# Moving the read-out of three of eight scan steps from VectorE to GpSimd in a two-layer Mamba, mixture and butterfly network

## The chip, the cores and the metric

The kernel runs on one core of one Trainium2 chip. The metric is device time in microseconds, of one launch. The names of the engines in the profile are PE (TensorE matmul), PEld (TensorE weight load), DVE (VectorE), ACT (ScalarE), POOL (GpSimd) and SP (SyncE, which only issues DMAs here).

## The reference

Eight sequences of 512 tokens with 256 features go through four blocks, each followed by a residual (`x + block(x)`) and a layer norm: a Mamba block, a top-1 mixture of eight experts, a second Mamba block, and a feed-forward block with butterfly matrices. Only the two Mamba blocks are touched. Their core, with 512 channels `d` and 16 states `n`, is

```python
dA  = exp(delta[..., None] * A)                      # A = -exp(A_log)
dBu = delta[..., None] * B_var[:, :, None, :] * u[..., None]
def step(h, inp):                                    # over the 512 tokens
    da, dbu, c = inp
    h = da * h + dbu
    y = einsum('bdn,bn->bd', h, c)
    return (h, y)
y = y + u * D
out = (y * silu(z)) @ out_proj_w.T
```

All data is fp32.

## The kernel before

**Tiling.** Each Mamba block walks over B = 8 sequences (`b`, or `g = lay*8 + b` counted over both layers). A sequence has 32 steps (`STEPS`): 4 chunks of 128 channels (`c`) by 8 pairs of states (`j`, `PAIRS = 8`), so step s is chunk s // 8 and pair s % 8. A step handles [128 channels, 2 states, 512 tokens], 1024 elements for each partition.

**A step on the engines.** GpSimd makes the input term `dbu = du * B` into one of four SBUF slots (`input_terms`, L460). ScalarE writes the decays `exp(delta*A)` into one of two PSUM slots `ring` (`decays`, L627 and L629). VectorE scans: `h = decay*h + dbu`, written over the decays in PSUM (`scan`, L1098), and multiplies h by C into one of two SBUF slots `prod` (`read_out`, L1108). TensorE adds the two states of `prod` into the PSUM bank `y` of the chunk through an identity matrix (`state_sum`, L862), after it has opened the chunk with the skip term (L860).

**The waits between them.** `input_terms` of step s waits until the scan of s-4 is done (`scan_done`). `decays` of s waits until the product of s-2 is made. `scan` waits for its decays and its input term, `read_out` for its scan and for the sum of s-2 (`y_summed`), `state_sum` for its product. When a chunk is summed, VectorE multiplies it by the gate (`gate`, L1115, one step into the next chunk). Each engine executes in program order; a wait holds all that stands behind it.

**The next sequence's preparation** is laced between the steps of the present one, at step numbers written out in `PE_AT`, `ACT_AT`, `DVE_AT`, `POOL_AT`. It has transposes (`pre_T`), the input projection (`pre_X`), three convolution taps a chunk on VectorE (`conv`, L1088), a SiLU, the small projections (`pre_xdbl`, `pre_dt`), the softplus on ScalarE (`pre_delta`, with its last part on GpSimd, `add_tail`, L442), the gate's projection (`gate_Z`, L836) and its way out of PSUM (`take_z`, L615). The previous sequence's output projection (`project`, L846), residual, statistics and norm (`norm_power` on GpSimd, L430 to L435) are laced in too. On GpSimd `chunk_du` (L450) comes ahead of the first step of each chunk. `gate_Z` of chunks 2 and 3 reuses the PSUM banks of chunks 0 and 1, so it waits for `take_z` of those.

**B and C rows.** SP spreads the rows of B and C of the next sequence over all partitions, one DMA of 1 MB for each pair (`spread_state_rows`, L287). Each waits until the last use of the pair in the present sequence (`prod_made`).

Of the kernel before, what the change touches and what calls it, by code (L numbers as in the profile page):

```python
# [5 lines left out]
ALU = mybir.AluOpType  # L6
# [10 lines left out]
def build(nc, hbm, out):  # L17
    P = 128
# [22 lines left out]
    with ctx:  # L41
# [38 lines left out]

        PAIRS = N // 2
        STEPS = C * PAIRS
        DBU = 4
        with ExitStack() as own:
            def sb1(name, shape, dt=FP32):
                return own.enter_context(nc.sbuf_tensor(name, shape, dt))
# [101 lines left out]
        prod_made, y_summed, y_free = sem("prod_made"), sem("y_summed"), sem("y_free")  # L188
# [49 lines left out]
        W_DMAS = 9  # L238
        FOLDS = 5

        PE_AT = dict(out=(1, 2, 3, 4), T=(5, 7), X=(8, 8, 10, 11), xdbl=16, dt=(18, 18, 19, 19), Z=(23, 24, 25, 26))
        ACT_AT = dict(xT=(7, 9), u_init=(10, 11, 13, 14), norm=18, u=17, xdbl=19, delta=21, z=(27, 28, 29, 30), zs=31)
        DVE_AT = dict(gate=0, res=(4, 6), stats=7, conv=(10, 11, 13, 14))
        POOL_AT = dict(norm=16, delta=27)

        block = ctx.enter_context(nc.Block())

# [10 lines left out]
        def _(sp):  # L260
# [29 lines left out]
            def state_rows(lay):  # L290
                for b in range(B):
                    g = lay * B + b
                    store_state_rows(g)
                    for j in range(PAIRS):
                        if b:
                            sp.wait_ge(prod_made, STEPS * g - PAIRS + j + 1)
                        spread_state_rows(g, j)

            def batch_rows(p):
# [43 lines left out]
                             yt[:, s, :, :]).then_inc(y_stored[s], 16)  # L343

            def experts():
                sp.wait_ge(prod_made, STEPS * B)
                for dst, src in (
                    (gate_w[:, :, :], hbm["gate_w"].rearrange("(k p) e -> p k e", p=P)),
                    (gate_b[:, 0, :], hbm["gate_b"].broadcast_to([P, E])),
                ):  # L350
                    sp.dma_start(dst, src).then_inc(gate_loaded, 16)
                load_gate_rows()
                for dst, src in (
                    (far_w[:, 0, :, :, :], hbm["up_w"][NEAR:STAGES, :, :].rearrange("s (q p) w -> p s q w", p=P)),
                    (far_w[:, 1, :, :, :], hbm["down_w"][NEAR:STAGES, :, :].rearrange("s (q p) w -> p s q w", p=P)),
                    (va[:, :, 0:D], hbm["w_con"].rearrange("(f p) d -> p f d", p=P)),
                    (up_b[:, :], hbm["up_bias"]),
                ):
                    sp.dma_start(dst, src).then_inc(far_loaded, 16)
                sp.dma_start(w_exp[:, :, :], hbm["w_exp"].rearrange("(f p) d -> p f d", p=P)).then_inc(dense_loaded, 16)  # L360
                load_weights(1)
                sp.wait_ge(routed, 1)
                load_expert(0, 0, True)
                load_expert(1, 1, True)
                sp.wait_ge(scattered, 16 * NT)
                load_rows(0, 0)
                load_rows(1, 1)
                with sp.Fori(1, TILES // 2) as h:
                    for s in range(2):
                        load_tile(2 * h + s, s)  # L370
                        store_tile(2 * h + s - 2, s)
                load_tile(TILES - 1, 0)
                for j in (TILES - 3, TILES - 2, TILES - 1):
                    store_tile(j, j % 2)
                sp.wait_ge(down_folded, 1)
                sp.dma_start(down_dense, bf_m[:, :, :].rearrange("p a f -> p (a f)")).then_inc(dense_stored, 16)
                sp.wait_ge(up_folded, 1)
                sp.dma_start(up_dense, bf_t[:, :, :].rearrange("p a f -> p (a f)")).then_inc(dense_stored, 16)

            def last_layer():  # L380
                sp.wait_ge(prod_made, 2 * STEPS * B)
# [29 lines left out]
        def _(pool):  # L411
# [42 lines left out]
            def input_terms(g, s):  # L454

                c, j = divmod(s, PAIRS)
                if c == 0:
                    pool.wait_ge(bc_loaded[j], 16 * (g + 1))
                ge(pool, scan_done, STEPS * g + s - DBU + 1)
                nc.gpsimd.tensor_tensor(out=dbu[:, s % DBU, :, :], in0=du[:, c:c + 1, :].broadcast_to([P, 2, L]),  # L460
                                        in1=rows_bc[:, 2 * j:2 * j + 2, 0, :], op=ALU.mult).then_inc(dbu_made, 1)

            def mamba(lay):
                add_tail(lay * B)
                for b in range(B):
                    g = b + lay * B
                    for s in range(STEPS):
                        if b and s == POOL_AT["norm"]:
                            norm_power(g - 1 + lay * B, True)
                        if b < B - 1 and s == POOL_AT["delta"]:  # L470
                            add_tail(g + 1)
                        if s % PAIRS == 0:
                            chunk_du(g, s // PAIRS)
                        input_terms(g, s)
                norm_power(2 * lay * B + B - 1)

            def experts():
# [95 lines left out]
        def _(act):  # L573
# [215 lines left out]
        def _(pe):  # L789
# [62 lines left out]
            def state_sum(g, s):  # L852

                c, j = divmod(s, PAIRS)
                pe.wait_ge(prod_made, STEPS * g + s + 1)
                if j == 0:
                    ge(pe, y_free, C * g + c - 1)
                    pe.wait_ge(skip_made, C * (g // B + 1))
                    pe.wait_ge(u_ready, g + 1)
                    nc.tensor.matmul(y[:, c % 2, :], skip[:, c, :], half(u, g)[:, c, :], start=True, stop=False)  # L860
                for i in range(2):
                    m = nc.tensor.matmul(y[:, c % 2, :], ident[:, :], prod[:, s % 2, i, :],  # L862
                                         start=False, stop=(j == PAIRS - 1 and i == 1))
                m.then_inc(y_summed, 1)

            def mamba(lay):
# [214 lines left out]
        def _(dve):  # L1081
# [11 lines left out]
            def scan(g, s):  # L1093

                dve.wait_ge(dA_ready, STEPS * g + s + 1)
                dve.wait_ge(dbu_made, STEPS * g + s + 1)
                h = flat(ring[:, s % 2, :, :])
                nc.vector.tensor_tensor_scan(out=h, data0=h, data1=flat(dbu[:, s % DBU, :, :]), initial=0.0,  # L1098
                                             op0=ALU.mult, op1=ALU.add).then_inc(scan_done, 1)

            def read_out(g, s):
# [5 lines left out]
                ge(dve, y_summed, STEPS * g + s - 1)  # L1107
                nc.vector.tensor_tensor(out=prod[:, s % 2, :, :], in0=ring[:, s % 2, :, :],  # L1108
                                        in1=rows_bc[:, 2 * j:2 * j + 2, 1, :], op=ALU.mult).then_inc(prod_made, 1)

            def gate(g, c):
# [32 lines left out]
            def mamba(lay):  # L1144
# [12 lines left out]
                for b in range(B):  # L1157
                    g = b + lay * B
                    for s in range(STEPS):
                        scan(g, s)  # L1160
                        read_out(g, s)
                        if s % PAIRS == DVE_AT["gate"]:
                            if s:
# [246 lines left out]
```

## Time and profile before

| | us |
|---|---|
| median of 3 runs | 2953.61 (2948.73 to 2958.37) |
| profiled execution, its own time | 2953.89 |
| its span, first to last instruction | 2952.1 |
| granted TensorE clock, mean | 0.91 |

The two Mamba blocks take 1053.7 us (from the first scan at 60.01 us to the last gate product at 1113.75 us) and 1052.0 us (1650.34 to 2702.34). Between and behind them stand the mixture and the feed-forward block. Read the profile by sequence: one sequence is 32 steps, and each of its engines repeats the same pattern.

### The profile page before, as it was taken

The page shows a single profiled execution, that of the slowest core. Times are in us where ns is not written, and L with a number is a line of the kernel's source. Part 1 is how long each engine was busy: PE and PEld are TensorE (multiplying, and loading weights), DVE is VectorE, ACT ScalarE, POOL GpSimd, SP SyncE. Part 2 cuts the span into 40 slices and gives each one's busy share as a digit, 9 for nine tenths or more (in the row PEclk, how much of TensorE's full clock was granted, in tenths as well). Part 3 has the DMA queues.
Part 4 walks back from the last instruction along what each step waited for, and adds up shares of the span by engine and source line. Part 5 has one row for each costly group of instructions (what it writes and reads, how often), then busy time and mean ns, then how long its engine had stood idle before and what let it go on. Part 6 is the DMA issues. An engine that isn't in the chain of part 4 may idle for free.

```text
span 2952.1 us, 21200 instructions
## 1 busy us (share of the span) xinstructions
PE 2220.4 (75%) x6232; PEld 1148.7 (39%) x6232; DVE 2151.1 (73%) x1791; ACT 1328.8 (45%) x2392; POOL 1604.0 (54%) x893
## 2 busy tenths in 40 slices
PE   4876777777777756499995577777776777767998
PEld 1332323232332326388882223233332323223665
DVE  3988989898988993100025889898988989896222
ACT  4555454646455441122233454646555454643221
POOL 3665766666665761783004766666665766663000
PEclk7998999999998996699997789889999999899999
DMA  7020302203030304586643211303030312201000
GB/s 277 1 114 1 114 30 86 87 29 115 1 114 1 114 0 140 205 303 219 197 155 105 102 65 51 114 1 115 1 114 2 114 39 76 97 19 54 36 36 22
DMA packets 99455, 255.72 MB, mean 87 GB/s; under 512 B 17041, under 2 KB 68625, under 8 KB 80674
## 3 DMA queue, kind: packets, MB, share of 16 engines
q1 hardware_dynamic: 93122, 227.37, 21.7%
q0 software_dynamic: 6240, 27.27, 2.5%
q8 instruction: 40, 0.66, 0.1%
q14 instruction: 53, 0.43, 0.0%
HBM read 222.63 MB, written 23.59 MB: 83 GB/s over the span
## 4 chain that ended last, share of the span: by engine, by line
PE 39%; DVE 36%; issue 13%; ACT 8%; POOL 2%; DMA 1%; DVEq 0%; PEld 0%; SPq 0%; POOLq 0%; PEldq 0%; ACTq 0%
DVE ring L1098 25%; PE y L862 11%; PE pj L981 5%; DVE prod L1108 5%; PE pj L1060 4%; DVE u L1088 3%; PE ring L968 3%; PE y L968 3%; PE y L860 2%; ACT ring L629 2%; PE ring L1047 2%; PE y L1047 2%; PE pj L836 2%; PE pj L818 2%; PE pj L827 1%
## 5 line engine op out<-in xcount | busy, mean ns | idle before, releaser
L460 POOL TENSOR_TENSOR dbu<-du,rows_bc 128x1024 f32<-128x1024 f32 x512 | 1205.0, 2358 | 704.0 <-DVE ring L1098 698.9
L862 PE MATMUL y<-prod,ident 128*128 128x512 f32 x2048 | 1077.6, 656 | 463.1 <-DVE prod L1108 461.9
L1098 DVE TENSOR_TENSOR_SCAN ring<-ring,dbu 128x1024 f32<-128x1024 f32 x512 | 1171.4, 2288 | 152.0 <-ACT ring L629 116.5
L862 PEld LDWEIGHTS y<-prod,ident 128*128 128x128 f32 x2048 | 387.7, 203 | 1082.4 <-DVE prod L1108 706.1
L629 ACT ACTIVATE ring<-delta,a_neg 128x512 f32<-128x512 f32 (+1 forms) x1024 | 657.7, 673 | 0.6
L1108 DVE TENSOR_TENSOR prod<-ring,rows_bc 128x1024 f32<-128x1024 f32 x512 | 626.6, 1224 | 20.5 <-PE y L862 3.0
L627 ACT ACTIVATE ring<-zero_col 128x1 f32<-128x1 f32 x512 | 87.1, 170 | 881.2 <-DVE prod L1108 864.4
L1263 DVE TENSOR_TENSOR yt<-pj,b 128x512 f32<-128x512 f32 x23 | 15.9, 692 | 330.6 <-PE pj L981 330.6
L860 PE MATMUL y<-u,skip 128*128 128x512 f32 x128 | 81.3, 721 | 132.7 <-DVE prod L1108 132.7
L981 PE MATMUL pj<-w,hid 128*128 128x256 f32 x736 | 162.7, 379 | 0.0
L430 POOL TENSOR_SCALAR ve<-mv 128x4 f32<-128x4 f32 x32 | 7.4, 231 | 277.4 <-DVE mv L1134 276.3
L1088 DVE SCALAR_TENSOR_TENSOR u<-pj,conv_w,u 128x511 f32<-128x511 f32 (+2 forms) x192 | 143.0, 746 | 15.4 <-ACT u L584 10.9
L513 POOL DMA_INDIRECT prod<-y_sorted,dest x32 | 32.3, 1009 | 219.7 <-DMA y_sorted<-yt 210.9
L981 PEld LDWEIGHTS pj<-w,hid 128*128 128x128 f32 x736 | 138.1, 190 | 17.9
L811 PE MATMUL pj<-xT,w_in 128*128 128x512 f32 x256 | 128.2, 636 | 15.9 <-DVE u L1088 14.0
L1341 DVE TENSOR_TENSOR x<-x,pj 128x512 f32 x16 | 11.0, 688 | 160.3 <-PE pj L1060 160.3
L846 PE MATMUL pj<-w_out,yz 128*128 128x256 f32 x512 | 120.2, 379 | 1.6 <-DVE yz L1115 1.6
L836 PE MATMUL pj<-xT,w_in 128*128 128x512 f32 x256 | 120.5, 593 | 0.0
L717 ACT ACTIVATE hid<-ring,b 128x256 f32<-128x256 f32 x92 | 38.6, 471 | 168.9 <-PE ring L968 168.9
L846 PEld LDWEIGHTS pj<-w_out,yz 128*128 128x128 f32 x512 | 97.1, 190 | 40.2 <-issue 26.8
L1060 PE MATMUL pj<-f_down,f_hid 128*128 128x256 f32 x512 | 111.8, 379 | 0.0
L442 POOL TENSOR_TENSOR delta<-delta,yz 128x512 f32<-128x512 f32 x64 | 79.2, 1272 | 49.7 <-ACT yz L610 49.7
(147 smaller groups left out, 2167.3 us busy)
## 6 DMA issues: line engine op xcount, KB each, us to landing
rows_bc<-xdbl_scratch SPq DMA_DIRECT2D x128, 1024.0 KB, 4.7
w<-in_W SPq DMA_DIRECT2D x46, 1024.0 KB, 5.7
bf_w<-in_up_w POOLq DMA_DIRECT2D x7, 1024.0 KB, 6.5
bf_w<-in_down_w POOLq DMA_DIRECT2D x7, 1024.0 KB, 7.0
x_sorted<-zero_row SPq DMA_DIRECT2D x1, 5888.0 KB, 28.7
xg<-x_sorted SPq DMA_DIRECT2D x23, 256.0 KB, 5.8
y_sorted<-yt SPq DMA_DIRECT2D x23, 256.0 KB, 5.9
g_rows<-x SPq DMA_DIRECT2D x8, 512.0 KB, 3.0
```

The lines of the kernel that those rows point to most:

```text
L460: nc.gpsimd.tensor_tensor(out=dbu[:, s % DBU, :, :], in0=du[:, c:c + 1, :].broadcast_to([P, 2, L]), in1=rows_bc[:, 2 * j:2 * j + 2, 0, :], ...
L629: a = nc.scalar.activation(ring[:, s % 2, i, i:L], half(delta, g)[:, c, i:L], ACT.Exp, scale=a_neg[:, c, 2 * j + i:2 * j + i + 1])
L836: i = nc.tensor.matmul(pj[:, c % 2, :], w_in[:, k, DI + c * P:DI + (c + 1) * P], xT[:, k, :], start=(k == 0), stop=(k == K - 1))
L846: m = nc.tensor.matmul(pj[:, i // 2, (i % 2) * D:(i % 2 + 1) * D], half(yz, g)[:, c, i * P:(i + 1) * P], w_out[:, c, :], start=(c == 0), s ...
L860: nc.tensor.matmul(y[:, c % 2, :], skip[:, c, :], half(u, g)[:, c, :], start=True, stop=False)
L862: m = nc.tensor.matmul(y[:, c % 2, :], ident[:, :], prod[:, s % 2, i, :], start=False, stop=(j == PAIRS - 1 and i == 1))
L968: m = nc.tensor.matmul(banks[2 + f // 2][:, (f % 2) * TS:(f % 2 + 1) * TS], w1[:, s, k, f * P:(f + 1) * P], xgT[:, k, :], start=(k == 0), ...
L981: m = nc.tensor.matmul(banks[6 + s][:, r * D:(r + 1) * D], hid[:, f, r * P:(r + 1) * P], w2[:, s, f, :], start=(f == 0), stop=(f == FB - 1))
L1060: m = nc.tensor.matmul(banks[6 + i // 2][:, (i % 2) * D:(i % 2 + 1) * D], f_hid[:, f, i * P:(i + 1) * P], f_down[:, f, :], start=(f == 0), ...
L1088: nc.vector.scalar_tensor_tensor(out=half(u, g)[:, c, k:L], in0=pj[:, c % 2, 0:L - k], scalar=conv_w[:, c, PAD - k:PAD - k + 1], in1=half( ...
L1098: nc.vector.tensor_tensor_scan(out=h, data0=h, data1=flat(dbu[:, s % DBU, :, :]), initial=0.0, op0=ALU.mult, op1=ALU.add).then_inc(scan_do ...
L1108: nc.vector.tensor_tensor(out=prod[:, s % 2, :, :], in0=ring[:, s % 2, :, :], in1=rows_bc[:, 2 * j:2 * j + 2, 1, :], op=ALU.mult).then_inc ...
```

## The change

In pairs 0, 2 and 5 of every eight (`POOL_READ`), VectorE's scan writes h over its input term in SBUF and not over the decays in PSUM. VectorE does no read-out of such a step. GpSimd multiplies h by C in place, in the same SBUF slot, right behind the input term six steps on (`read_out(t)` with t = s - (DBU-1)). TensorE sums this slot directly. It takes these sums late: `sums_at(s)` puts the sum of such a step q behind that of step q+3, or at the chunk's last step (`SUM_AFTER = 3`). Within a chunk the order is 1, 3, 0, 4, 2, 6, 7, 5.

The input terms have seven slots. The term of step t reuses the slot of t-7: it waits for that scan where VectorE read it out (`scan_done`, from PSUM), and for that sum where GpSimd did (`y_summed`). The decays of s wait for the scan of s-2 where that scan left PSUM, and for its product elsewhere. The numbers in `PE_AT`, `ACT_AT`, `DVE_AT` and `POOL_AT` move by zero to two steps, and the gate product comes at s % 8 == 1. The loads of B and C rows wait for the last use of their pair on whichever engine has it; two later stages wait for `y_summed` where they waited for `prod_made`.

```diff
-        DBU = 4
+        DBU = 7
+        POOL_READ = (0, 2, 5)
+        SUM_AFTER = 3
...
+        def sums_at(s):
+            first = s - s % PAIRS
+            late = [q for q in range(first, first + PAIRS)
+                    if by_pool(q) and min(q + SUM_AFTER, first + PAIRS - 1) == s]
+            return ([] if by_pool(s) else [s]) + late
...
-        PE_AT = dict(out=(1, 2, 3, 4), T=(5, 7), X=(8, 8, 10, 11), xdbl=16, dt=(18, 18, 19, 19), Z=(23, 24, 25, 26))
-        ACT_AT = dict(xT=(7, 9), u_init=(10, 11, 13, 14), norm=18, u=17, xdbl=19, delta=21, z=(27, 28, 29, 30), zs=31)
-        DVE_AT = dict(gate=0, res=(4, 6), stats=7, conv=(10, 11, 13, 14))
-        POOL_AT = dict(norm=16, delta=27)
+        PE_AT = dict(out=(2, 3, 4, 5), T=(6, 8), X=(9, 9, 11, 12), xdbl=17, dt=(19, 19, 20, 20), Z=(23, 24, 25, 26))
+        ACT_AT = dict(xT=(8, 10), u_init=(11, 12, 14, 15), norm=19, u=18, xdbl=20, delta=22, z=(29, 30, 31, 31), zs=31)
+        DVE_AT = dict(gate=1, res=(5, 7), stats=8, conv=(11, 12, 14, 15))
+        POOL_AT = dict(norm=17, delta=27)
...
-                ge(pool, scan_done, STEPS * g + s - DBU + 1)
-                nc.gpsimd.tensor_tensor(out=dbu[:, s % DBU, :, :], in0=du[:, c:c + 1, :].broadcast_to([P, 2, L]),
+                t = STEPS * g + s
+                if t >= DBU:
+                    if by_pool(t - DBU):
+                        pool.wait_ge(y_summed, summed(t - DBU))
+                    else:
+                        pool.wait_ge(scan_done, t - DBU + 1)
+                nc.gpsimd.tensor_tensor(out=dbu[:, t % DBU, :, :], in0=du[:, c:c + 1, :].broadcast_to([P, 2, L]),
                                         in1=rows_bc[:, 2 * j:2 * j + 2, 0, :], op=ALU.mult).then_inc(dbu_made, 1)
+            def read_out(t):
+                j = t % PAIRS
+                pool.wait_ge(scan_done, t + 1)
+                h = dbu[:, t % DBU, :, :]
+                nc.gpsimd.tensor_tensor(out=h, in0=h, in1=rows_bc[:, 2 * j:2 * j + 2, 1, :],
+                                        op=ALU.mult).then_inc(pool_prod, 1)
...
                         input_terms(g, s)
+                        t = STEPS * g + s - (DBU - 1)
+                        if t >= STEPS * lay * B and by_pool(t):
+                            read_out(t)
...
-                ge(act, prod_made, STEPS * g + s - 1)
+                t = STEPS * g + s - 2
+                if t >= 0:
+                    if by_pool(t):
+                        act.wait_ge(scan_done, t + 1)
+                    else:
+                        act.wait_ge(prod_made, dve_reads(t))
...
-                        state_sum(g, s)
+                        for q in sums_at(s):
+                            state_sum(g, q)
...
-                nc.vector.tensor_tensor_scan(out=h, data0=h, data1=flat(dbu[:, s % DBU, :, :]), initial=0.0,
+                nc.vector.tensor_tensor_scan(out=term if by_pool(t) else decay, data0=decay, data1=term, initial=0.0,
                                              op0=ALU.mult, op1=ALU.add).then_inc(scan_done, 1)
...
                         scan(g, s)
-                        read_out(g, s)
+                        if not by_pool(s):
+                            read_out(g, s)
```

## Rows read from the trace of the kernel before

**Rows 1.** The page, part 1: busy us, share of the span, instructions.

```profile
PE 2220.4 (75%) x6232; PEld 1148.7 (39%) x6232; DVE 2151.1 (73%) x1791; ACT 1328.8 (45%) x2392; POOL 1604.0 (54%) x893
```

**Rows 2.** The page, part 5: groups; busy, mean ns | idle before, releaser.

```profile
L460 POOL TENSOR_TENSOR dbu<-du,rows_bc 128x1024 f32<-128x1024 f32 x512 | 1205.0, 2358 | 704.0 <-DVE ring L1098 698.9
L1098 DVE TENSOR_TENSOR_SCAN ring<-ring,dbu 128x1024 f32<-128x1024 f32 x512 | 1171.4, 2288 | 152.0 <-ACT ring L629 116.5
```

**Rows 3.** Timeline of DVE at the sequences' borders: start us, us, instruction, idle before.

```profile
60.01 2.30 DVE L1098 TENSOR_TENSOR_SCAN ring<-ring,dbu 128x1024 f32<-128x1024 f32 x1 [31.78 <-POOL dbu L460]
...
193.22 2.30 DVE L1098 TENSOR_TENSOR_SCAN ring<-ring,dbu 128x1024 f32<-128x1024 f32 x1 [0.41 <-ACT ring L629]
...
424.66 2.30 DVE L1098 TENSOR_TENSOR_SCAN ring<-ring,dbu 128x1024 f32<-128x1024 f32 x1 [7.37 <-ACT ring L629]
...
995.47 2.30 DVE L1098 TENSOR_TENSOR_SCAN ring<-ring,dbu 128x1024 f32<-128x1024 f32 x1 [0.42 <-ACT ring L629]
...
1113.75 0.69 DVE L1115 TENSOR_TENSOR yz<-y,yz 128x512 f32<-128x512 f32 x1 [2.08 <-PE y L862]
...
1650.34 2.30 DVE L1098 TENSOR_TENSOR_SCAN ring<-ring,dbu 128x1024 f32<-128x1024 f32 x1 [3.65 <-POOL dbu L460]
...
2702.34 0.69 DVE L1115 TENSOR_TENSOR yz<-y,yz 128x512 f32<-128x512 f32 x1 [2.08 <-PE y L862]
```

**Rows 4.** Timeline of DVE, one chunk's convolution, and one undisturbed step.

```profile
369.62 2.31 DVE L1088 SCALAR_TENSOR_TENSOR u<-pj,conv_w,u 128x511 f32<-128x511 f32 x3
...
402.21 1.22 DVE L1108 TENSOR_TENSOR prod<-ring,rows_bc 128x1024 f32<-128x1024 f32 x1
403.35 2.29 DVE L1098 TENSOR_TENSOR_SCAN ring<-ring,dbu 128x1024 f32<-128x1024 f32 x1
405.68 1.22 DVE L1108 TENSOR_TENSOR prod<-ring,rows_bc 128x1024 f32<-128x1024 f32 x1
```

**Rows 5.** Timeline of POOL: terms back to back, chunk_du, norm_power, add_tail.

```profile
57.57 18.49 POOL L460 TENSOR_TENSOR dbu<-du,rows_bc 128x1024 f32<-128x1024 f32 x8
...
314.28 1.27 POOL L450 TENSOR_TENSOR du<-delta,u 128x512 f32<-128x512 f32 x1
315.63 2.36 POOL L460 TENSOR_TENSOR dbu<-du,rows_bc 128x1024 f32<-128x1024 f32 x1
...
376.66 0.23 POOL L430 TENSOR_SCALAR ve<-mv 128x4 f32<-128x4 f32 x1
...
378.58 1.27 POOL L450 TENSOR_TENSOR du<-delta,u 128x512 f32<-128x512 f32 x1
...
429.34 4.95 POOL L442 TENSOR_TENSOR delta<-delta,yz 128x512 f32<-128x512 f32 x4
```

**Rows 6.** Timeline, all engines, the last product of layer 1 and its sum.

```profile
2699.04 1.22 DVE L1108 TENSOR_TENSOR prod<-ring,rows_bc 128x1024 f32<-128x1024 f32 x1
...
2700.32 1.98 PE L862 MATMUL y<-prod,ident 128*128 128x512 f32 x4 [1.48 <-DVE prod L1108]
```

**Rows 7.** Timeline, the work around gate_Z and take_z.

```profile
410.50 1.28 ACT L629 ACTIVATE ring<-delta,a_neg 128x512 f32<-128x512 f32 x2
...
433.55 1.88 PE L836 MATMUL pj<-xT,w_in 128*128 128x512 f32 x4
...
440.57 0.57 ACT L615 ACTIVATE yz<-pj 128x512 f32<-128x512 f32 x1
```

**Rows 8.** The page, part 6: KB each, us from issue to landing.

```profile
rows_bc<-xdbl_scratch SPq DMA_DIRECT2D x128, 1024.0 KB, 4.7
```

**Rows 9.** Timeline of PE: sums of a step behind idle times of two lengths.

```profile
390.28 3.50 PE L862 MATMUL y<-prod,ident 128*128 128x512 f32 x4 [3.70 <-DVE prod L1108]
...
528.95 1.98 PE L862 MATMUL y<-prod,ident 128*128 128x512 f32 x4 [2.33 <-DVE prod L1108]
```

**Rows 10.** Windows: us; busy PE, PEld, DVE, ACT, POOL; granted clock; DMA share; GB/s.

```profile
390.20:394.00 3.80, 3.50 (x4) 0.96 (x4) 3.73 (x5) 1.39 (x3) 1.20 (x1) 0.55 0.00 0
320.00:324.00 4.00, 2.39 (x5) 0.97 (x6) 3.96 (x4) 3.86 (x5) 2.89 (x2) 1.00 0.86 320
```

More of the change, by code:

```diff
@@ L187, in build @@
         dA_ready, dbu_made, scan_done = sem("dA_ready"), sem("dbu_made"), sem("scan_done")
-        prod_made, y_summed, y_free = sem("prod_made"), sem("y_summed"), sem("y_free")
+        prod_made, pool_prod = sem("prod_made"), sem("pool_prod")
+        y_summed, y_free = sem("y_summed"), sem("y_free")
         out_ps, res_done = sem("out_ps"), sem("res_done")
@@ L239, in build, with by_pool, dve_reads, pool_reads @@
         FOLDS = 5
-        PE_AT = dict(out=(1, 2, 3, 4), T=(5, 7), X=(8, 8, 10, 11), xdbl=16, dt=(18, 18, 19, 19), Z=(23, 24, 25, 26))
-        ACT_AT = dict(xT=(7, 9), u_init=(10, 11, 13, 14), norm=18, u=17, xdbl=19, delta=21, z=(27, 28, 29, 30), zs=31)
-        DVE_AT = dict(gate=0, res=(4, 6), stats=7, conv=(10, 11, 13, 14))
-        POOL_AT = dict(norm=16, delta=27)
+        def by_pool(t):
+            return t % PAIRS in POOL_READ
+        def dve_reads(t):
+            return sum(not by_pool(i) for i in range(t + 1))
+        def pool_reads(t):
+            return sum(by_pool(i) for i in range(t + 1))
+        def sums_at(s):
[3 more added lines that the diff above has]
+            return ([] if by_pool(s) else [s]) + late
+        DVE_READS = [s for s in range(STEPS) if not by_pool(s)]
+        SUM_ORDER = [q for s in range(STEPS) for q in sums_at(s)]
+        def summed(t):
+            return t // STEPS * STEPS + SUM_ORDER.index(t % STEPS) + 1
+        PE_AT = dict(out=(2, 3, 4, 5), T=(6, 8), X=(9, 9, 11, 12), xdbl=17, dt=(19, 19, 20, 20), Z=(23, 24, 25, 26))
+        ACT_AT = dict(xT=(8, 10), u_init=(11, 12, 14, 15), norm=19, u=18, xdbl=20, delta=22, z=(29, 30, 31, 31), zs=31)
+        DVE_AT = dict(gate=1, res=(5, 7), stats=8, conv=(11, 12, 14, 15))
+        POOL_AT = dict(norm=17, delta=27)
         block = ctx.enter_context(nc.Block())
@@ L295, in state_rows @@
                         if b:
-                            sp.wait_ge(prod_made, STEPS * g - PAIRS + j + 1)
+                            last = STEPS * g - PAIRS + j
+                            if by_pool(last):
+                                sp.wait_ge(pool_prod, pool_reads(last))
+                            else:
+                                sp.wait_ge(prod_made, dve_reads(last))
                         spread_state_rows(g, j)
@@ L345, in experts @@
             def experts():
-                sp.wait_ge(prod_made, STEPS * B)
+                sp.wait_ge(y_summed, STEPS * B)
                 for dst, src in (
@@ L380, in last_layer @@
             def last_layer():
-                sp.wait_ge(prod_made, 2 * STEPS * B)
+                sp.wait_ge(y_summed, 2 * STEPS * B)
                 for dst, src in (
@@ L474, in mamba @@
                         input_terms(g, s)
+                        t = STEPS * g + s - (DBU - 1)
+                        if t >= STEPS * lay * B and by_pool(t):
+                            read_out(t)
+                for t in range(STEPS * (lay + 1) * B - DBU + 1, STEPS * (lay + 1) * B):
+                    if by_pool(t):
+                        read_out(t)
                 norm_power(2 * lay * B + B - 1)
@@ L625, in decays @@
                     act.wait_ge(delta_ready, C * g + c + 1)
-                ge(act, prod_made, STEPS * g + s - 1)
+                t = STEPS * g + s - 2
+                if t >= 0:
+                    if by_pool(t):
+                        act.wait_ge(scan_done, t + 1)
+                    else:
+                        act.wait_ge(prod_made, dve_reads(t))
                 nc.scalar.activation(ring[:, s % 2, 1, 0:1], zero_col[:, :], ACT.Copy)
@@ L854, in state_sum @@
                 c, j = divmod(s, PAIRS)
-                pe.wait_ge(prod_made, STEPS * g + s + 1)
-                if j == 0:
+                t = STEPS * g + s
+                order = SUM_ORDER[c * PAIRS:(c + 1) * PAIRS]
+                if by_pool(t):
+                    pe.wait_ge(pool_prod, pool_reads(t))
+                    term = dbu[:, t % DBU, :, :]
+                else:
+                    pe.wait_ge(prod_made, dve_reads(t))
+                    term = prod[:, (dve_reads(t) - 1) % 2, :, :]
+                if s == order[0]:
                     ge(pe, y_free, C * g + c - 1)
@@ L861, in state_sum @@
                 for i in range(2):
-                    m = nc.tensor.matmul(y[:, c % 2, :], ident[:, :], prod[:, s % 2, i, :],
-                                         start=False, stop=(j == PAIRS - 1 and i == 1))
+                    m = nc.tensor.matmul(y[:, c % 2, :], ident[:, :], term[:, i, :],
+                                         start=False, stop=(s == order[-1] and i == 1))
                 m.then_inc(y_summed, 1)
@@ L1096, in scan @@
                 dve.wait_ge(dbu_made, STEPS * g + s + 1)
-                h = flat(ring[:, s % 2, :, :])
-                nc.vector.tensor_tensor_scan(out=h, data0=h, data1=flat(dbu[:, s % DBU, :, :]), initial=0.0,
+                t = STEPS * g + s
+                decay, term = flat(ring[:, s % 2, :, :]), flat(dbu[:, t % DBU, :, :])
+                nc.vector.tensor_tensor_scan(out=term if by_pool(t) else decay, data0=decay, data1=term, initial=0.0,
                                              op0=ALU.mult, op1=ALU.add).then_inc(scan_done, 1)
@@ L1106, in read_out @@
                     dve.wait_ge(bc_loaded[j], 16 * (g + 1))
-                ge(dve, y_summed, STEPS * g + s - 1)
-                nc.vector.tensor_tensor(out=prod[:, s % 2, :, :], in0=ring[:, s % 2, :, :],
+                k = dve_reads(STEPS * g + s) - 1
+                if k >= 2:
+                    dve.wait_ge(y_summed, summed(DVE_READS[(k - 2) % len(DVE_READS)] + (k - 2) // len(DVE_READS) * STEPS))
+                nc.vector.tensor_tensor(out=prod[:, k % 2, :, :], in0=ring[:, s % 2, :, :],
                                         in1=rows_bc[:, 2 * j:2 * j + 2, 1, :], op=ALU.mult).then_inc(prod_made, 1)
@@ L1160, in mamba @@
                         scan(g, s)
-                        read_out(g, s)
+                        if not by_pool(s):
+                            read_out(g, s)
                         if s % PAIRS == DVE_AT["gate"]:
-                            if s:
+                            if s >= PAIRS:
                                 gate(g, s // PAIRS - 1)
```

## Prediction

> **What bounds the kernel now.** I read the page's busy shares first. VectorE is busy 73% of the span and GpSimd 54%, but these are averages over stages with other limits [rows 1]. The groups say more about the Mamba blocks. GpSimd waits 698.9 us for VectorE's scan ahead of its input terms, while VectorE waits 152.0 us ahead of its scans, most of it for ScalarE's decays [rows 2]. So GpSimd is well ahead of VectorE, and VectorE sets the pace. The timeline at the borders gives the pace. In layer 0, sequence 0 starts at 60.01, sequence 1 at 193.22 (133.2 us), sequence 7 at 995.47 (133.7 us each for sequences 1 to 6), and the last gate product comes at 1113.75 (118.3 us, since sequence 7 prepares no next one). Layer 1 takes 1052.0 us [rows 3]. The 133.7 us add up on VectorE. A step is 1.14 us from product to scan and 2.33 us from scan to product, 3.47 us, 32 times 111.0; four convolutions of 2.31 are 9.2 [rows 4]; the waits of 7.37 and 0.4 us for ScalarE's softplus and SiLU are 7.8 [rows 3]; gates, residual and statistics make the rest, some 5.5.
>
> GpSimd's own work in a sequence: eight terms back to back take 18.49 us, of which the last one 2.36, so one every 2.30 us, 32 times 73.6. From chunk_du to the term behind it is 1.35 us, four times 5.4. add_tail is 4.9, norm_power 1.9 (376.66 to 378.58) [rows 5]. That is 85.8 of 133.7 us. There seems to be room for 48 us of other work.
>
> **VectorE's side of the change.** It loses 12 products a sequence. A product with its scan costs 3.47 us; a scan alone should cost 2.2 to 2.3 us from start to start, by its own 2.29. I take 2.25, so 12 times 1.2 is 14.6 us less. No row shows a scan of this size written to SBUF. The product writes as many elements to SBUF in 1.22 us, so the write is not what makes the scan 2.29, and I take no extra; the bounds are nothing and another 2.3 us a scan (27 us a sequence), which would bring VectorE to 148. ScalarE's softplus block is now covered by one step of 3.47 and one of 2.3, not two of 3.47, which lengthens that stall by 1.2. VectorE would need 133.7 - 14.6 + 1.4 = 120.5 us a sequence. If it stayed the bound, this would be a gain.
>
> **GpSimd's side.** It gains 12 multiplies. The nearest row is add_tail, also in place and full in both inputs: four of 512 elements in 4.95 us [rows 5], 2.47 for 1024 with the fixed part twice. I take the term's own 2.30 (2.36 for one alone); the upper bound adds 0.2 each, 2.3 us a sequence. Without waits GpSimd would stand at 85.8 + 27.6 = 113.4 us, below VectorE's 120.5.
>
> But the waits decide. In GpSimd's order, the read-out of t = s - 6 stands right behind the term of s, and the next instruction is the term of s + 1, whose slot is that of s + 1 - 7 = t. It must wait until TensorE has summed exactly the slot that GpSimd has just multiplied. Seven slots don't help: the read-out itself comes so late that no slot is left behind it. What is a product on VectorE today becomes a round trip from GpSimd to TensorE and back, twelve times a sequence, and all later terms are queued behind it on GpSimd. Its price stands in the trace: the last product ends at 2699.04 + 1.22 = 2700.26, its four matmuls begin at 2700.32 and take 1.98 [rows 6], and VectorE's gate, which waits for the sum, begins at 2702.34 [rows 3]. That is 2.08 us with an idle TensorE at full clock. It can't be less than the 1.98 of the matmuls.
>
> So a read-out costs GpSimd 2.36 + 2.08 = 4.44 us, twelve times 53.3. The sequence is 73.6 + 5.4 + 53.3 + 4.9 + 1.9 = 139.2, less 1.9 since norm_power at step 17 runs while the sum of step 10 is awaited: 137.3 us. That is above VectorE's 120.5 and above today's 133.7. VectorE's stalls for ScalarE don't add: it has 17 us of slack. Seven sequences are 961.1. The last, from its first to its last term, takes 31 x 2.30 + 3 x 1.35 + 12 x 4.44 = 128.6, and then two read-outs and a sum, 6.7: 135.4 us, against 118.3. The layer is 1096.5, both are 2193.0, today 2105.7: **+87**.
>
> **What the moved steps add.** TensorE's gate_Z of chunk 2 stands at step 25 and that of chunk 3 at 26, and they wait for take_z, which has moved on ScalarE from 27 and 28 to 29 and 30. Behind them on TensorE stand the sums of 27 and 24, and GpSimd's term of 31 waits for that of 24. Let F be the end of the term of 27. GpSimd's own way is the read-out of 21 with its wait (4.4), terms 28 to 30 (6.9), the read-out of 24 and its sum (4.4): F + 15.8. The other way starts with VectorE's gate, held until the sum of 21 (F + 5.0 with its own 0.6), then scan 26 (2.3), scans and products 27 and 28 (7.0): F + 14.3. Then decays of 1.28 with some 0.2 around, take_z 0.57, gate_Z 1.88 [rows 7], and the two sums, 1.8 each: F + 21.9. That is 6.0 us more, in the 14 sequences that prepare another: **+84**. The bounds are nothing, if VectorE is ahead there, and 8 us, if it is late by one wait of 2.08 more.
>
> The spreading of row pairs 2 and 5 now waits for GpSimd's own last read-out of them, and the term that needs the new rows is 2.08 + 2.30 = 4.4 us behind. Issue to landing is 4.7 us [rows 8], some 5.1 with the wait: 0.7 us twice, 14 sequences, **+20** (bounds 0 and, with transfers queued behind one another, 60).
>
> **TensorE's clock.** TensorE now sits in GpSimd's loop, and it idles until a read-out comes. Between two read-outs GpSimd spends 9 to 11 us; filled with TensorE's other work of 1.9 us pieces this leaves some 3 us idle ahead of eight of the twelve late sums, by my placing. A sum behind 3.70 us of idle time took 3.50 us, one behind 2.33 us took 1.98 [rows 9]. In the first stretch the granted clock was 0.55, so mostly the lower of the two levels, 1.2 GHz; in a stretch of ordinary steps it was 1.00 [rows 10]. Three microseconds lie between the two rows. I take three of the eight at 1.3 us more (a little under the 1.5 between the two rows, since the idle time is shorter), 3.9 us a sequence: **+62**. The bounds are 0 and eight at 1.8 (1.5 by the rows and some that last on), 14.4 us a sequence, +230. The Trainium skill (TensorE: Matmul & The Clock Gate, Part 1) says that an array that has been idle goes to 1.2 GHz and returns to 2.4 GHz after it has been kept busy; the trace agrees with its 0.55. Taken strictly for all eight, that rule is the third rival below, where the sum comes to 3375 and not 3207.
>
> **The sum.** The profiled execution took 2953.9 us of its own time, its span 2952.1, the median of the runs 2953.6. 2953.9 + 87 + 84 + 20 + 62 = **3207 us**, 148.6 us a sequence.
>
> **Rivals.** (1) The loop bounds, but VectorE and TensorE keep clear of the gate_Z chain and of low clocks: 2954 + 87 = 3041. For it: the 84 hangs on a chain of nine pieces. Against: the first of them, the gate held by the sum of 21, comes from the same loop. (2) Low clocks everywhere, 14.4 us a sequence: 2954 + 87 + 84 + 20 + 230 = 3375. (3) The other side: the wait behind a read-out is hidden, if the term's wait is met early or the round trip is much shorter than it looks. GpSimd has 113 us, VectorE bounds with 120.5: 13.2 less in 14 sequences, some 10 in the two last ones, 2954 - 205 = 2749. It decides where the wait behind a read-out is below 2.08 - 14.9/12 = 0.84 us. Against it: the matmuls alone are 1.98. (4) The change does what it says but VectorE's scans to SBUF are dear, 27 us: VectorE at 148 beside GpSimd at 149, each waiting for the other, some 3250.
>
> **Chances and range.** Forecast 0.62 (3110 to 3300 by its bounds), rival 1 0.14, rival 2 0.11, rival 3 0.08, rival 4 0.05. The range 3030 to 3330 takes in the forecast and rivals 1 and 4 and leaves out 3 and most of 2. A measurement of this kernel can tell about 0.3%, 9 us. Faster 0.08, within it 0.02, slower 0.90.
>
> **What the profile would show.** GpSimd's terms wait for TensorE (L862's successor), some 190 times, near 2 us or more each; today they wait for the scan. GpSimd's busy time rises by 192 x 2.36 to some 2057 us, VectorE's falls by 192 x 1.22 to some 1916. VectorE's scans wait for GpSimd's terms, and its gates wait for a sum in most chunks. TensorE's waits name GpSimd, and the granted clock in the Mamba blocks is lower. gate_Z waits for take_z in each sequence, with a term of 31 that starts some 6 us late. I am wrong if the terms behind a read-out start at once, if VectorE still has no waits for GpSimd, or if TensorE's late sums have no idle time ahead.

## The result and the profile after

The changed kernel takes 3322.6 us (median of 4 runs, 3314.6 to 3325.2), against 2952.5 us before (4 runs): a ratio of 1.125 [1.122, 1.127], 370 us slower. The forecast was 3207 us, in a range of 3030 to 3330. The direction and the mechanism were right; the size was 116 us too small. The measured time stands 7 us below the upper end of the range, and above the 3110 to 3300 that the forecast's own bounds gave. The times of kernels are medians of runs in the ordinary state; one run of e8, 3870.1 us at a clock of 0.55, is left out.

The page of the changed kernel, part 1 (busy us, share of the span, instructions) and six groups of part 5 (busy, mean ns | idle before, what ended it):

```profile
PE 2407.1 (72%) x6232; PEld 1242.0 (37%) x6232; DVE 1924.5 (58%) x1599; ACT 1325.5 (40%) x2392; POOL 2034.7 (61%) x1085
...
L493 POOL TENSOR_TENSOR dbu<-du,rows_bc 128x1024 f32<-128x1024 f32 x512 | 1193.0, 2351 | 654.1 <-PE y L921 648.7
L921 PE MATMUL y<-dbu,ident 128*128 128x512 f32 x768 | 573.7, 889 | 557.5 <-POOL dbu L501 556.9
L1159 DVE TENSOR_TENSOR_SCAN ring<-ring,dbu 128x1024 f32<-128x1024 f32 x320 | 730.3, 2282 | 326.3 <-ACT ring L681 174.0
L921 PE MATMUL y<-prod,ident 128*128 128x512 f32 x1280 | 684.5, 664 | 120.9 <-DVE prod L1171 120.7
...
L1159 DVE TENSOR_TENSOR_SCAN dbu<-ring,dbu 128x1024 f32<-128x1024 f32 x192 | 437.8, 2280 | 37.0 <-POOL dbu L493 35.8
...
L501 POOL TENSOR_TENSOR dbu<-dbu,rows_bc 128x1024 f32<-128x1024 f32 x192 | 451.1, 2350 | 0.0
```

Read it against [rows 2]. GpSimd's input terms waited 698.9 us for VectorE's scan; now they wait 648.7 us, and for TensorE. TensorE's late sums (`y<-dbu`) wait 556.9 us for GpSimd. The two wait for each other, and a matmul of a late sum lasts 889 ns on average, one of an ordinary sum 664. VectorE, which was the bound, is busy 58% of the span. A scan to SBUF lasts 2280 ns, one to PSUM 2282.

The chain of work that ended last, by engine, says it in one row (the page, part 4; shares of the span):

```profile
POOL 48%; PE 34%; issue 14%; DVE 3%; DMA 1%; ACT 0%; POOLq 0%; DVEq 0%; PEld 0%; SPq 0%; PEldq 0%; ACTq 0%
```

Before, TensorE held 39% of that chain, VectorE 36% and GpSimd 2%.

The timeline shows a turn of the loop. First GpSimd in sequence 2 of the changed kernel (start us, us, instruction, idle before and its releaser):

```profile
343.93 2.36 POOL L501 TENSOR_TENSOR dbu<-dbu,rows_bc 128x1024 f32<-128x1024 f32 x1
354.25 2.34 POOL L493 TENSOR_TENSOR dbu<-du,rows_bc 128x1024 f32<-128x1024 f32 x1 [7.97 <-PE y L921]
356.55 1.27 POOL L478 TENSOR_TENSOR du<-delta,u 128x512 f32<-128x512 f32 x1
...
410.23 2.34 POOL L501 TENSOR_TENSOR dbu<-dbu,rows_bc 128x1024 f32<-128x1024 f32 x1
416.05 6.99 POOL L493 TENSOR_TENSOR dbu<-du,rows_bc 128x1024 f32<-128x1024 f32 x3 [3.48 <-PE y L921]
423.00 2.36 POOL L501 TENSOR_TENSOR dbu<-dbu,rows_bc 128x1024 f32<-128x1024 f32 x1
427.48 2.36 POOL L493 TENSOR_TENSOR dbu<-du,rows_bc 128x1024 f32<-128x1024 f32 x1 [2.12 <-PE y L921]
...
512.71 1.27 POOL L478 TENSOR_TENSOR du<-delta,u 128x512 f32<-128x512 f32 x1
```

Then TensorE in the same stretch:

```profile
412.62 3.35 PE L921 MATMUL y<-dbu,ident 128*128 128x512 f32 x4 [3.80 <-POOL dbu L501]
...
425.41 1.98 PE L921 MATMUL y<-dbu,ident 128*128 128x512 f32 x4 [0.96 <-POOL dbu L501]
```

Each read-out on GpSimd (L501) is followed by a wait for the sum of the same slot. Where TensorE had been idle for 0.96 us its sum takes 1.98 us and GpSimd waits 2.12; where it had been idle for 3.80 us the sum takes 3.35 and GpSimd waits 3.48. From the first chunk_du of sequence 2 (356.55) to that of sequence 3 (512.71) it is 156.2 us, against 133.7 before and 148.6 forecast.

The two Mamba blocks take 1236.8 us (61.70 to 1298.45) and 1233.4 us (1836.45 to 3069.88), against 1053.7 and 1052.0 [rows 3]. That is 364.5 of the 371 us between the two spans.

### The profile page after: what moved, and what is told of

Same layout as the page of the kernel before. It is cut to its first block, busy times and chain, and to the rows that moved or that the text cites. A ratio compares the mean times of both kernels' runs of the same rounds, so it can differ in the third digit from the quotient of the medians.

```text
span 3323.4 us, 21005 instructions
## 1 busy us (share of the span) xinstructions
PE 2407.1 (72%) x6232; PEld 1242.0 (37%) x6232; DVE 1924.5 (58%) x1599; ACT 1325.5 (40%) x2392; POOL 2034.7 (61%) x1085
## 4 chain that ended last, share of the span: by engine, by line
POOL 48%; PE 34%; issue 14%; DVE 3%; DMA 1%; ACT 0%; POOLq 0%; DVEq 0%; PEld 0%; SPq 0%; PEldq 0%; ACTq 0%
POOL dbu L493 29%; PE y L921 16%; POOL dbu L501 13%; PE pj L1041 5%; PE pj L1120 3%; PE ring L1028 2%; POOL du L478 2%; PE y L1028 2%; POOL delta L470 2%; PE ring L1107 2%; PE y L1107 2%; POOL x_sorted L541 1%; DVE ring L1159 1%; DVE dbu L1159 1%; PE y L989 1%
## 5 line engine op out<-in xcount | busy, mean ns | idle before, releaser
L493 POOL TENSOR_TENSOR dbu<-du,rows_bc 128x1024 f32<-128x1024 f32 x512 | 1193.0, 2351 | 654.1 <-PE y L921 648.7
L921 PE MATMUL y<-dbu,ident 128*128 128x512 f32 x768 | 573.7, 889 | 557.5 <-POOL dbu L501 556.9
L1159 DVE TENSOR_TENSOR_SCAN ring<-ring,dbu 128x1024 f32<-128x1024 f32 x320 | 730.3, 2282 | 326.3 <-ACT ring L681 174.0
L921 PE MATMUL y<-prod,ident 128*128 128x512 f32 x1280 | 684.5, 664 | 120.9 <-DVE prod L1171 120.7
L921 PEld LDWEIGHTS y<-dbu,ident 128*128 128x128 f32 x768 | 183.7, 262 | 871.8 <-POOL dbu L501 713.4
L1159 DVE TENSOR_TENSOR_SCAN dbu<-ring,dbu 128x1024 f32<-128x1024 f32 x192 | 437.8, 2280 | 37.0 <-POOL dbu L493 35.8
L921 PEld LDWEIGHTS y<-prod,ident 128*128 128x128 f32 x1280 | 270.6, 218 | 500.1 <-issue 326.2
L501 POOL TENSOR_TENSOR dbu<-dbu,rows_bc 128x1024 f32<-128x1024 f32 x192 | 451.1, 2350 | 0.0
L1171 DVE TENSOR_TENSOR prod<-ring,rows_bc 128x1024 f32<-128x1024 f32 x320 | 391.8, 1224 | 30.3 <-PE y L921 19.8
L1178 DVE TENSOR_TENSOR yz<-y,yz 128x512 f32<-128x512 f32 x64 | 44.3, 692 | 290.7 <-PE y L921 290.7
```

The source lines that it names most:

```text
L493: nc.gpsimd.tensor_tensor(out=dbu[:, t % DBU, :, :], in0=du[:, c:c + 1, :].broadcast_to([P, 2, L]), in1=rows_bc[:, 2 * j:2 * j + 2, 0, :], ...
L501: nc.gpsimd.tensor_tensor(out=h, in0=h, in1=rows_bc[:, 2 * j:2 * j + 2, 1, :], op=ALU.mult).then_inc(pool_prod, 1)
L921: m = nc.tensor.matmul(y[:, c % 2, :], ident[:, :], term[:, i, :], start=False, stop=(s == order[-1] and i == 1))
L1159: nc.vector.tensor_tensor_scan(out=term if by_pool(t) else decay, data0=decay, data1=term, initial=0.0, op0=ALU.mult, op1=ALU.add).then_in ...
L1171: nc.vector.tensor_tensor(out=prod[:, k % 2, :, :], in0=ring[:, s % 2, :, :], in1=rows_bc[:, 2 * j:2 * j + 2, 1, :], op=ALU.mult).then_inc ...
```

## The experiments

Each kernel was timed beside the kernel before in the same job; edits are against the changed kernel. The kernel before took 2952.5 to 2956.6 us in the four jobs, so times of different jobs can be compared to some 4 us.

### e1: the read-out four steps behind its term

```diff
-                        t = STEPS * g + s - (DBU - 1)
+                        t = STEPS * g + s - 4
...
-                for t in range(STEPS * (lay + 1) * B - DBU + 1, STEPS * (lay + 1) * B):
+                for t in range(STEPS * (lay + 1) * B - 4, STEPS * (lay + 1) * B):
```

> GpSimd's read-out stands 4 steps behind its input term and not 6; the slots stay seven, so two more terms stand between a read-out and the term that needs its sum. The round-trip theory (GpSimd waits for TensorE's sum right behind each read-out): the two terms, 4.6 us, cover a wait of 2.1 to 4.0 us; GpSimd's idle time ahead of its terms names VectorE's scan again; VectorE sets the pace with 120.5 us a sequence and some 6 us for the gate_Z chain and ScalarE; 2953.9 - 7 x 16 = 2842 us, between 2760 and 2920. The rival that the twelve multiplies as such, or what they and the scans to SBUF do to each other, cost the time: still above 3200 us. The rival that the moved steps cost it: above 3200 us too.

Measured: 2891.7 us, 0.978 [0.977, 0.980] of before, 431 us less than the changed kernel. All twelve multiplies are still on GpSimd, and its busy time is the same (2030.6 us against 2034.7). So neither the multiplies nor the scans to SBUF nor their sharing of the memory made the loss; the place of the read-out in GpSimd's order did. GpSimd's waits for the late sums fell from 648.7 to 225.2 us (view of the waits: us in total, times, longest):

```profile
POOL dbu L493 <- PE y L921: 225.2, 84, 7.9
```

The time is inside the range that was expected, 50 us above its centre. One part of the expectation failed: GpSimd's terms do not wait for VectorE's scan again; what they wait for is still TensorE's sums.

### e2: take_z back to its old steps

```diff
-        ACT_AT = dict(..., z=(29, 30, 31, 31), zs=31)
+        ACT_AT = dict(..., z=(27, 28, 29, 30), zs=31)
```

> take_z goes back to ScalarE's steps 27, 28, 29, 30, all else as changed. The theory of the gate_Z chain: the wait of 7.97 us ahead of the term of step 31 shrinks by some 4 to 6 us, once in each of 14 sequences: 3322.6 - 56 to 84, so 3239 to 3267 us. The rival that the round trip alone makes all waits, and this one would only move elsewhere: no change, 3310 to 3330 us.

Measured: 3264.2 us, 58 us less. The wait of 7.97 us ahead of the term of step 31 became one of 3.60 us:

```profile
346.50 2.35 POOL L493 TENSOR_TENSOR dbu<-du,rows_bc 128x1024 f32<-128x1024 f32 x1 [3.60 <-PE y L921]
```

That is 4.4 us in 14 sequences, 61 us, which agrees with the 58. The chain is real. It gives back less than the 6.0 us of the prediction, because gate_Z stays ahead of this sum in TensorE's order also with take_z in its old place. GpSimd's read-out is done at 342.90 (340.55 + 2.35), and TensorE comes to its sum at 344.54, behind gate_Z and an ordinary sum, without idle time and at full speed:

```profile
339.39 3.60 PE L888 MATMUL pj<-xT,w_in 128*128 128x512 f32 x8
342.82 1.88 PE L921 MATMUL y<-prod,ident 128*128 128x512 f32 x4
344.54 1.88 PE L921 MATMUL y<-dbu,ident 128*128 128x512 f32 x4
```

### e3: TensorE kept busy while it waits

Ahead of each late sum of pairs 2 and 5 TensorE does three matmuls with a zero weight into the same bank. They leave y as it is.

```diff
                 if by_pool(t):
+                    pe.wait_ge(fill_made, 1)
+                    for _ in range(3 if j else 0):
+                        nc.tensor.matmul(y[:, c % 2, :], no_weight[:, :], half(u, g)[:, c, :], start=False, stop=False)
                     pe.wait_ge(pool_prod, pool_reads(t))
```

> Ahead of each late sum of pairs 2 and 5 TensorE does three matmuls with zero weights, 2.6 us of the 2.7 to 6.7 us in which it waits for GpSimd; they add nothing to y. The clock theory: the late sums of these pairs, now 3.4 to 3.8 us, go to some 2.0 us; eight waits a sequence fall by 1.3 to 1.6 us; 12 us a sequence, 3322.6 - 190 = 3130 us, at least 3200 if half of them stay slow. The rival that these sums are long for another reason, as GpSimd and TensorE reading the same memory: 3320 us or more, since the fill can only delay.

Measured: 3208.9 us, 114 us less, with 768 matmuls more in the profile (it counts two for each of the 384 in the code). The late matmuls fell from 889 to 680 ns (one group of the page), and the granted clock rose from 0.844 to 0.912:

```profile
L927 PE MATMUL y<-dbu,ident 128*128 128x512 f32 x768 | 424.6, 680 | 216.4 <-POOL dbu L504 216.3
```

On GpSimd in this run most waits behind these read-outs are the 2.1 us of the prediction:

```profile
385.67 6.97 POOL L496 TENSOR_TENSOR dbu<-du,rows_bc 128x1024 f32<-128x1024 f32 x3 [2.12 <-PE y L927]
...
397.06 6.98 POOL L496 TENSOR_TENSOR dbu<-du,rows_bc 128x1024 f32<-128x1024 f32 x3 [2.12 <-PE y L927]
...
488.82 2.35 POOL L496 TENSOR_TENSOR dbu<-du,rows_bc 128x1024 f32<-128x1024 f32 x1 [10.33 <-PE y L927]
```

The expectation of 190 us was too high: the fill did not reach every sum. In this sequence the first of the eight waits is still 3.98 us; its sum was slow, behind the fill and 4.15 us more of idle time:

```profile
347.76 3.78 PE L927 MATMUL y<-dbu,ident 128*128 128x512 f32 x4 [4.15 <-POOL dbu L504]
```

The term behind the gate_Z chain waits 10.33 us here, where the changed kernel had 7.97; of the seven such waits in layer 0 two are over 10 us, the other five 7.97 to 8.14. That the sums are long for the clock, and not for two engines reading one memory, is shown: the same slots were read as before.

### e4 and e8: nothing on GpSimd, with the moved steps, and with take_z back

```diff
-        POOL_READ = (0, 2, 5)
+        POOL_READ = ()
```

> No step is read out on GpSimd; seven slots and all moved steps stay. My theory, by which the loss is in the round trip and in the chain that it feeds: VectorE bounds again, 2953 us with up to 2 us a sequence more or less for the moved steps, 2930 to 2990. The rival that the moved steps cost much by themselves: above 3040 us.

Measured: 3089.4 us, 1.045 [1.044, 1.047] of before. The expectation of 2930 to 2990 failed, and the rival held: the moved steps, with the seven slots, cost 133 us by themselves when VectorE sets the pace. VectorE's timeline in this run shows where:

```profile
472.04 1.22 DVE L1171 TENSOR_TENSOR prod<-ring,rows_bc 128x1024 f32<-128x1024 f32 x1 [5.29 <-PE y L921]
...
479.07 1.22 DVE L1171 TENSOR_TENSOR prod<-ring,rows_bc 128x1024 f32<-128x1024 f32 x1 [3.60 <-PE y L921]
```

The products wait for sums that stand behind gate_Z on TensorE, and on TensorE gate_Z waits for take_z, which ScalarE now does two steps later:

```profile
466.54 3.68 PE L888 MATMUL pj<-xT,w_in 128*128 128x512 f32 x4 [5.29 <-ACT yz L662]
```

The same kernel with take_z at 27, 28, 29, 30 tested this:

> No read-out on GpSimd, moved steps kept, but take_z back at 27, 28, 29, 30. With take_z moved this took 3089 us, with VectorE's products waiting 5.29 and 3.60 us for TensorE behind gate_Z in each sequence. If that chain is what the moved steps cost: 8.9 us in 14 sequences less, 125 us: 2964 us, 2945 to 2980. If another moved step costs it: above 3000 us.

Measured: 2946.4 us, 0.998 [0.997, 0.999] of before. The other moved steps and the seven slots together cost nothing; take_z alone made 143 us.

### e5: both repairs

The edits of e1 and e2 together.

> Read-out 4 steps behind its input term, and take_z at ScalarE's steps 27, 28, 29, 30. In the run with the read-out 4 behind alone, 2892 us, the gate_Z chain still cost VectorE two waits of 3.61 and 2.92 us a sequence. My theory: both go, 14 sequences, down to 91 us less: 2800 to 2850 us, faster than both kernels. The rival that the time then moves to another wait (ScalarE's softplus stall of 9.8 us, or a late sum): 2870 us or more.

Measured: 2826.0 us, 0.956 [0.954, 0.958] of before: 127 us faster than the kernel before and 497 us faster than the changed one. A sequence takes 125.4 us (first chunk_du at 303.86, the next one's at 429.25). What VectorE still waits for is mostly ScalarE's softplus block, as in the kernel before:

```profile
404.13 2.30 DVE L1159 TENSOR_TENSOR_SCAN ring<-ring,dbu 128x1024 f32<-128x1024 f32 x1 [9.84 <-ACT ring L681]
```

### e6 and e7: five and three behind, take_z back

The edit of e1 with 5 and with 3 in place of 4.

> The same with the read-out 5 behind: one term of 2.3 us stands between a read-out and the term that needs its sum. My theory: it covers a round trip at full clock (2.1 us) and leaves up to 1.6 us where the clock is low, on an engine that has some 7 us of slack a sequence: within 30 us of the run with 4 behind. The rival that each step of distance is worth as much as the one from 6 to 4 (430 us for two): some 200 us slower than that run.

Measured: 2929.2 us, 0.992 [0.990, 0.994] of before, 103 us slower than e5. Neither expectation held: not within 30 us, and not 200. One term of 2.3 us covers the shortest round trip and no more. A sequence takes 130.0 us (312.97 to 442.95). In it GpSimd waits 15.7 us for sums, beside its own work of 113.4 by the prediction, where some 7 us had been counted as slack. Not all of these waits come from the clock. The longest, between these two terms, is one that does not:

```profile
394.72 2.35 POOL L493 TENSOR_TENSOR dbu<-du,rows_bc 128x1024 f32<-128x1024 f32 x1
401.41 2.35 POOL L493 TENSOR_TENSOR dbu<-du,rows_bc 128x1024 f32<-128x1024 f32 x1 [4.35 <-PE y L921]
```

TensorE at that moment, in the same run:

```profile
397.63 1.98 PE L921 MATMUL y<-prod,ident 128*128 128x512 f32 x4 [1.04 <-DVE prod L1171]
399.45 1.88 PE L921 MATMUL y<-dbu,ident 128*128 128x512 f32 x4
```

The late sum ran at 399.45 at full speed, but it stands behind the sum of a product that VectorE had only just made. So a late sum can be held from two sides: by GpSimd's read-out and by VectorE's product ahead of it in TensorE's order.

> The same with the read-out 3 behind: GpSimd may now lead VectorE by three steps at a read-out and has to wait for the scan more often. If the distance only has to cover the round trip: within 20 us of the run with 4 behind. If the short lead makes VectorE wait for input terms behind its stalls: 20 to 80 us slower.

Measured: 2831.5 us, 0.959 [0.957, 0.961] of before, 5 us from e5, as the first expectation had it. Three or four behind is nearly the same; five and six (e2, 3264.2 us) are not.

### e9: the round trip by itself

The edits of e2 and e3 together, the read-out six behind as in the changed kernel.

> The changed kernel, read-out 6 behind, with take_z back at 27 to 30 and TensorE kept busy with three zero matmuls ahead of the late sums of pairs 2 and 5: both additions to the round trip taken away, the round trip itself left. My theory: what is left is twelve waits of 2.1 us a sequence, 137.3 us a sequence, 2953.9 + 87 = 3041 us as rival 1 of the prediction has it, 3030 to 3070. If the round trip were not the base of the loss, and clocks and the gate_Z chain were all of it: 2960 us or less.

Measured: 3139.8 us, 1.064 [1.062, 1.066] of before. Neither expectation held, and the first came nearer. With both repairs the loss is still 186 us, 99 us more than the 87 of the prediction. A sequence is 144.1 us (339.39 to 483.53), not 137.3. Three of its waits are still long, 4.05, 3.56 and 3.98 us:

```profile
364.68 2.35 POOL L496 TENSOR_TENSOR dbu<-du,rows_bc 128x1024 f32<-128x1024 f32 x1 [4.05 <-PE y L927]
...
471.23 2.35 POOL L496 TENSOR_TENSOR dbu<-du,rows_bc 128x1024 f32<-128x1024 f32 x1 [3.56 <-PE y L927]
...
483.53 6.97 POOL L496 TENSOR_TENSOR dbu<-du,rows_bc 128x1024 f32<-128x1024 f32 x3 [3.98 <-PE y L927]
```

The first and the last of them are slow sums in spite of the fill, of 3.75 and 3.78 us; the last ran behind 4.16 us more of idle time. The one of 3.56 us is the place of the gate_Z chain. Its sum ran at full speed (1.88 us at 469.27), but the read-out was done at 467.66 and TensorE was busy with gate_Z and an ordinary sum until then, as in e2. The three are 5.4 us longer together than three of 2.08. So e9 takes away most of the two additions and not all of them. No kernel here had all twelve waits at 2.1 us; the 137.3 us themselves stay unproved, and the 186 us are an upper bound for the bare round trip.

### e10: the late sums one step later

```diff
-        SUM_AFTER = 3
+        SUM_AFTER = 4
```

on top of e5.

> The fastest kernel so far (read-out 4 behind, take_z back, 2826 us) with SUM_AFTER 4 in place of 3. GpSimd's terms still wait 157 us for late sums there, and TensorE waits 61 us for GpSimd at them. If TensorE's place in its order is too early for the read-out: 10 to 30 us faster. If the late sums are held by VectorE's product ahead of them: one more product to wait for, 10 to 40 us slower.

Measured: 2861.7 us, 0.969 [0.967, 0.970] of before, 36 us slower than e5. The second expectation held: with the read-out early, a later place in TensorE's order, behind one more of VectorE's products, only holds the sum longer. GpSimd's waits for sums rose from 156.7 to 196.4 us.

## Why the prediction was right in its direction and short in its size

**The bound before.** VectorE was the bound. Taking 12 of its products away made the kernel faster only once the read-out stood earlier (e1), and with take_z back as well (e5) by 8.3 us a sequence (133.7 to 125.4), where 13.2 had been reckoned.

**VectorE's side.** The busy time fell to 1924.5 us (1916 reckoned). A scan to SBUF costs what one to PSUM costs, 2280 and 2282 ns. The next scan starts 2.20 us after a scan alone (380.00 to 382.20 in the changed kernel's timeline), where 2.25 was taken. Rival 4 is out.

**GpSimd's side.** Its multiplies take 2350 ns (2.36 taken), its busy time is 2034.7 us (2057 reckoned).

**The round trip.** This is the step on which the prediction stood, and it held: 185 waits of terms for TensorE (some 190 reckoned), 2.12 us where the clock is full (2.08 reckoned), and 431 us back when the read-out is moved two steps forward (e1). Its price of 87 us was low, although its sum has a slip the other way. It gives all eight sequences of a layer twelve read-outs, and two more at the end. The first sequence of a layer has only ten, so 2 x 4.44 us a layer are counted too often, and the same reckoning gives 69 us. What remains in e9 is 186, part of it slow sums and gate_Z.

**The gate_Z chain.** The wait ahead of the term of step 31 is 7.97 us, where 2.08 + 6.0 had been worked out. That is 5.9 us above a bare round trip, as forecast. Only 4.4 of them came from the moved take_z (58 us, e2); the other 1.5 are gate_Z ahead of the sum in TensorE's order, wherever take_z stands. What the prediction didn't see is that the same moved numbers cost 143 us also with VectorE as the bound (e4 against e8): the change would have been slower without any read-out on GpSimd.

**The rows' DMAs.** The 20 us were wrong. No term waits for the rows in the changed kernel. That the longer waits behind the read-outs, 3.5 us and more in place of 2.1, leave the transfer enough time is argued, not shown. It fits that such waits appear in e3 and e9, with shorter waits behind the read-outs: 7.1 and 8.6 us in all. The landing of these DMAs went from 4.7 to 6.7 us in the median and cost nothing here.

**TensorE's clock.** This is the term of the sum that was mis-sized most clearly. Three slow sums of eight were taken, 62 us. In the sequence above, the waits behind the read-outs of pairs 2 and 5 are 3.98, 3.72, 3.68, 3.48, 3.92, 3.57 and 3.92 us, and 0.77 for the eighth, which norm_power hides in part. All eight places are where the prediction put them, with 2.7 to 6.7 us of idle time on TensorE ahead, and their sums take 2.69 to 3.78 us. Seven waits that are 1.4 to 1.9 us longer than 2.08 make 11.7 us a sequence, some 187 us. The fill of e3 gave back 114 of this, and in the kernel with take_z back 124 (e2 against e9). The trace of the kernel before had rows that [rows 9] left out, and they were slow behind shorter idle times than 3.70 us (PE of the kernel before):

```profile
261.77 3.78 PE L862 MATMUL y<-prod,ident 128*128 128x512 f32 x4 [3.26 <-DVE prod L1108]
...
794.94 3.78 PE L862 MATMUL y<-prod,ident 128*128 128x512 f32 x4 [2.58 <-DVE prod L1108]
```

With these, all eight sums behind some 3 us could have been taken as slow. The total of the waits agrees: 648.7 us were measured, and the prediction's terms for them were 369 for the round trips, 84 and 62, 515 together, 134 less; the time was short by 116, since the 20 us for the rows' DMAs, which are no such waits, did not come. The Trainium skill (TensorE: Matmul & The Clock Gate, Part 1) says that an idle array goes back to 1.2 GHz. The trace agrees for these late sums, none of which was at full speed, while the one behind 0.96 us of idle time was (1.98 us). Over the whole run the agreement is not strict: five late sums behind some 3.3 us of idle time took 1.98 us. The rule taken strictly for all eight is rival 2 (the prediction's text on the clock calls it the third). Its 3375 us are 52 above the measured time, and the forecast 116 below. So on the clock rival 2, with a chance of 0.11, was nearer than the forecast, and that the time still fell inside the range owes something to luck: the 20 us for the DMAs and the overcounted read-outs made up for part of what was missing.

**By sequence.** The forecast was 148.6 us for a sequence that prepares another, and 140.7 for the last of a layer (135.4, 3.9 for the clock, 1.35 for its first chunk_du). The first sequences of the layers took 142.7 and 142.2 us, the twelve in the middle 156.0 on average, the last ones 160.6 and 159.8 (1137.84 to 1298.45 in layer 0). So about 39 of the missing 116 us lie in the two last sequences. There TensorE has no preparation for another sequence to do, and GpSimd's twelve waits sum to 40.0 us in layer 0, where 25.0 had been counted; the prediction took these sequences as no slower than the others.

**Rival 3**, a hidden wait and 2749 us, was wrong for the kernel as it is. It comes nearest to the one with the read-out four behind and take_z back, which took 2826. Its limit of 0.84 us is worked out with the 135.4 us of the last sequence; with the 137.3 of the others it is 0.68, which changes nothing.

## What to carry to other kernels

Before an operation is handed to an engine with free time, look at what the next instruction on that engine waits for. A ring of slots gives no lead if the last user of a slot is issued right ahead of its next writer; the distance has to cover the whole round trip, at the slower clock too, and every engine in that loop holds work of the others behind it. The runs show this for the distance; a longer ring with the read-out left six steps behind was not run. When steps move, check each step that waits for the moved one, also on engines that weren't the bound: a kernel with only the moved steps costs one run and here found 143 us.

## What the runs showed of the hardware that was not expected

TensorE's sums were slow behind idle times that were shorter than the 3.70 us of [rows 9]: in the changed kernel a late sum took 3.43 us behind 2.72 us of idle time. The length of the idle time alone does not tell: in the same kernel an ordinary sum took 3.66 us behind 2.13 us, and a late sum 1.98 us behind 3.32. What else decides, these runs do not show. The three rows (PE of the changed kernel):

```profile
124.64 1.98 PE L921 MATMUL y<-dbu,ident 128*128 128x512 f32 x4 [3.32 <-POOL dbu L501]
...
385.78 3.66 PE L921 MATMUL y<-prod,ident 128*128 128x512 f32 x4 [2.13 <-DVE prod L1171]
...
471.58 3.43 PE L921 MATMUL y<-dbu,ident 128*128 128x512 f32 x4 [2.72 <-POOL dbu L501]
```

Work that computes nothing made a kernel faster: 768 more matmuls with zero weights on the waiting TensorE took the granted clock from 0.844 to 0.912 and the time from 3322.6 to 3208.9 us.
